# Destination rows of a graph network: one 64-row window per 1,024 edges with both fp16 halves stacked in one operand, loaded from a stored table

## The edit

The window becomes 64 nodes for each group instead of 128 for each pair. The two fp16 halves of its rows are stacked on the 128 partitions of one operand; the one-hot has a one in both halves, so one matmul a tile gives the sum that took two. The window's rows are no longer cut out by TensorE and copied by ScalarE: ScalarE's queue stores the table to DRAM once a stage (`store_windows`), and SyncE loads 2 x 64 rows a group at a start read from `first_i` (`load_w`), into four buffers. Scatters in layers 0 and 1 are 64 wide, start and stop in every group, and VectorE adds each group's window to the sums. The stored one-hots of the scatters have half the size. In layer 2 the nine terms of a message lie innermost in `yw`, so that the reduction reads them side by side. The path for unsorted edges, which these inputs don't take, is unchanged but for that layout.

```diff
     REST_T = (E - FULL * EC) % GT
-    WIN = 128
+    WIN = 64
     WIDTH = ROWS * BLOCKS
...
     ohx_dram = dram("onehots_x", [NG, 128, EC // 2], fp16)
-    ohm_dram = dram("onehots_m", [NG, 128, EC // 2], fp16)
+    ohm_dram = dram("onehots_m", [NG, 128, EC // 4], fp16)
+    tabA_dram = dram("table_a", [WIDTH, 2 * HID], fp16)
+    tabN_dram = dram("table_n", [WIDTH, 2 * F], fp16)
     tabB_dram = dram("table_b", [WIDTH, HID], fp32)
...
         zr = [sb(f"zr{b}", [128, GT, HID]) for b in range(2)]
-        yw = sb("yw", [128, GT, K2, F])
-        iota_i = yw[:, :, :, :].rearrange("p t k o -> p (t k o)")[:, 0:SPAN4].bitcast(i32)
+        yw_flat = sb("yw", [128, GT * F * K2])
+        yw = {k: yw_flat[:, 0:GT * F * k].rearrange("p (t o k) -> p t o k", o=F, k=k) for k in (K1, K2)}
+        iota_i = yw_flat[:, 0:SPAN4].bitcast(i32)
         msg = [sb(f"msg{b}", [128, GT, F]) for b in range(2)]
         parts = [sb(f"parts{b}", [128, GT, 2 * F + 1], fp16) for b in range(2)]
         spread = [sb(f"spread{b}", [128, GT, 128], fp16) for b in range(2)]
         spread7 = [oh[1][b][:, :, :].rearrange("p c e -> p (c e)")[:, 0:GT * 2 * Q7 * F]
                    .rearrange("p (t s q f) -> p t s q f", t=GT, s=2, f=F) for b in range(2)]
-        win = [sb(f"win{b}", [128, 2 * F], fp16) for b in range(2)]
+        win = [sb(f"win{k}", [128, F], fp16) for k in range(4)]
         P9 = 2 * F - 2 * HID
...
-        def start_of(eng, pair):
-
-            return eng.value_load(first_i[0:1, bass.ds(pair[0], 1)], min_val=0, max_val=WIDTH - WIN)
+        def start_of(eng, g):
+
+            return eng.value_load(first_i[0:1, bass.ds(g, 1)], min_val=0, max_val=WIDTH - WIN)
...
+            def load_w(turn, xbase, tab, f):
+
+                def load_group(g, b, pair):
+                    k = slot_of(b, pair)
+                    start = start_of(eng, g)
+                    if isinstance(g, int) and g == 0:
+                        eng.wait_ge(s_ta, (turn + 1) * 16)
+                    wait_reuse(eng, s_xg, xbase, g, 1, 4)
+                    for p in range(2):
+                        eng.dma_start(win[k][p * WIN:(p + 1) * WIN, 0:f],
+                                      tab[bass.ds(start, WIN), p * f:(p + 1) * f]).then_inc(s_lw[k], 16)
+                return load_group
+
             def load_m(sbase):
...
                     eng.wait_ge(s_di, 1)
-                    skewed(eng, [(0, wide(0, 1, 1, ND0)), (0, windowed), (3, store_x), (6, store_m)])
+                    skewed(eng, [(0, wide(0, 1, 1, ND0)), (0, windowed), (1, load_w(0, 0, tabA_dram, HID)),
+                                 (3, store_x), (6, store_m)])
                     for b in range(2):
                         eng.wait_ge(s_stx[b], NG * 8)
                         eng.wait_ge(s_stm[b], NG * 8)
                     with eng.Fori(0, ROUNDS - 1) as q:
                         eng.wait_ge(s_di, q * DENSE_PER_ROUND + (DENSE_PER_ROUND + 1))
                         base = q * NG + NG
-                        skewed(eng, [(0, load_by(base, ND0)), (0, load_x(base)), (2, load_m(base))])
+                        skewed(eng, [(0, load_by(base, ND0)), (0, load_x(base)),
+                                     (1, load_w(q + 1, base, tabA_dram, HID)), (2, load_m(base))])
                     skewed(eng, [(0, load_by(L1_BASE, (ND1, ND1))), (2, load_m(L1_BASE))])
-                    skewed(eng, [(0, load_x(L1_BASE))])
-                    skewed(eng, [(0, load_x(L2_BASE))])
+                    skewed(eng, [(0, load_x(L1_BASE)), (1, load_w(ROUNDS, L1_BASE, tabN_dram, F))])
+                    skewed(eng, [(0, load_x(L2_BASE)), (1, load_w(ROUNDS + 1, L2_BASE, tabN_dram, F))])
                 else:
...
-            def window_turns(table_done, free, fbase, per, two_f, turned=False):
-
-                def window_group(g, b, pair):
-                    if b:
-                        return
-                    start = start_of(eng, pair)
-                    if isinstance(g, int) and g == 0:
-                        eng.wait_ge(s_td, table_done * 4)
-                    gather_read(eng, free, fbase, g, per, turned)
-                    eng.matmul(bank[0][:, 0:two_f], tab_w[0:two_f, bass.ds(start, WIN)],
-                               ident16b[0:two_f, 0:two_f], start=True, stop=True).then_inc(s_wt, 2)
-                return window_group
-
-            def window_gathers(xbase, f, free, fbase, per, lbase, turned=False, more=(0, 0)):
+            def window_gathers(turn, f, free, fbase, per, lbase, turned=False, more=(0, 0)):
                 def gather_group(g, b, pair):
-                    eng.wait_ge(s_wc, xbase + g + (2 - b))
+                    k = slot_of(b, pair)
+                    eng.wait_ge(s_lw[k], loads_by(turn, g, k, 2))
                     if lbase is None:
                         eng.wait_ge(s_oh[0], g + 1)
                     else:
-                        eng.wait_ge(s_lx[slot_of(b, pair)], loads_by(lbase, g, slot_of(b, pair)))
-                    if b:
-                        gather_read(eng, free, fbase, g, per, turned)
-                    for k in range(more[b]):
-                        at = MORE_AT + k * HI * HID
-                        b_tile(b, k, bank[b][:, at:at + HI * HID])
+                        eng.wait_ge(s_lx[k], loads_by(lbase, g, k))
+                    gather_read(eng, free, fbase, g, per, turned)
+                    for n in range(more[b]):
+                        at = MORE_AT + n * HI * HID
+                        b_tile(b, n, bank[b][:, at:at + HI * HID])
                     if not more[b]:
                         lead(bank[b])
-                    from_x = oh[0][b][:, 0, :] if lbase is None else ohx8[slot_of(b, pair)]
+                    from_x = oh[0][b][:, 0, :] if lbase is None else ohx8[k]
                     for t in range(GT):
-                        for p in range(2):
-                            mm = eng.matmul(bank[b][:, t * f:(t + 1) * f], from_x[:, t * 128:(t + 1) * 128],
-                                            win[pair[1]][:, p * f:(p + 1) * f], start=p == 0, stop=p == 1)
+                        mm = eng.matmul(bank[b][:, t * f:(t + 1) * f], from_x[:, t * 128:(t + 1) * 128],
+                                        win[k][:, 0:f], start=True, stop=True)
                     mm.then_inc(s_xg, 1)
...
                     eng.wait_ge(s_lo, base + g + 1)
-                    if not b:
-                        wait_reuse(eng, s_ac, base, g, 1, 3)
+                    wait_reuse(eng, s_ac, base, g, 1)
                     if lbase is not None:
-                        lead(acc[pair[1]], not b)
+                        lead(acc[b])
                     to_m = ohm[b][:, :, 0:WIN] if lbase is None else ohm8[slot_of(b, pair)]
                     for t in range(GT):
-                        mm = eng.matmul(acc[pair[1]][0:m, 0:WIN], parts[b][:, t, p0:p0 + m], to_m[:, t, :],
-                                        start=b == 0 and t == 0, stop=b == 1 and t == GT - 1)
+                        mm = eng.matmul(acc[b][0:m, 0:WIN], parts[b][:, t, p0:p0 + m], to_m[:, t, :],
+                                        start=t == 0, stop=t == GT - 1)
                     mm.then_inc(s_sc, 1)
...
                     if windows:
-                        window_table(r, tabA, HID)
-                        skewed(eng, [(0, window_turns(r + 1, s_in, base, 1, 2 * HID)), (2, middle[1]),
+                        skewed(eng, [(2, middle[1]),
                                      (4, window_scatters(base, P9, 2 * HID + 1, lbase)),
                                      (0, rest_gathers(base, tabB, 4, lambda b: (2 + b,), MORE)),
-                                     (0, window_gathers(base, HID, s_in, base, 1, lbase, False, MORE)),
+                                     (0, window_gathers(r, HID, s_in, base, 1, lbase, False, MORE)),
                                      (1, middle[0])])
...
                 if windows:
-                    window_table(ROUNDS + 1, tabH, F)
-                    skewed(eng, [(0, window_turns(ROUNDS + 2, s_red, L3_BASE, 4, 2 * F)),
-                                 (1, window_gathers(L2_BASE, F, s_red, L3_BASE, 4, LOADS_3)),
-                                 (3, scatters7(OM3_BASE, NG))])
+                    skewed(eng, [(0, window_gathers(ROUNDS + 1, F, s_red, L3_BASE, 4, LOADS_3)),
+                                 (2, scatters7(OM3_BASE, NG))])
                     sums7(1)
...
                         y = banks[c % len(banks)][:, 0:per * k * F].rearrange("p (t k o) -> p t k o", k=k, o=F)
-                        eng.activation(yw[:, c * per:(c + 1) * per, k - 1, :], y[:, :, k - 1, :],
+                        eng.activation(yw[k][:, c * per:(c + 1) * per, :, k - 1], y[:, :, k - 1, :],
                                        ACT.Copy).then_inc(s_yb, 1)
...
-            def window_table(k, two_f):
-                for c in range(4):
-                    eng.wait_ge(s_tt, 4 * k + (c + 1))
```

(97 more changed lines are left out.)

## The computation

```python
h = relu(layernorm(x))
# layer 0, three rounds: gather both ends, a small network per edge, sum by destination, a network per node
e_in = concat([X[edge_dst], X[edge_src]]); msgs = mlp3(e_in)          # 32 -> 9 -> 9 -> 9
X = mlp3(concat([X, segment_sum(msgs, edge_dst)]))
# layer 1: 4 edge attributes, a 16x16 matrix per edge, mean by destination
msg = einsum('ei,eio->eo', v[src], (e @ enet_w.T + enet_b).reshape(-1, 16, 16))
# layer 2: 8 edge attributes and a bias; reads at the destination, adds at the source
transformed = einsum('ej,eij->ei', nodes[dst], (e8 @ kernel + bias).reshape(-1, 16, 16))
aggregated = segment_sum(transformed, src)
# layer 3: sum of h[dst] at the source, outer product with h[src], one product per node
messages = einsum('eu,ev,uvw->ew', h[src], h[dst], W_tp); out = segment_sum(messages, src) @ weight.T + bias
```

## The kernel as it stood

| | before |
|---|---|
| median of 3 runs | 3148.71 us (3141.43 to 3158.37) |
| profiled execution | 3168.77 us, span 3167.0 us |
| TensorE matmul busy, instructions | 2556.5 us (81%), 27,610 |
| TensorE weight load busy | 2029.6 us (64%) |
| VectorE busy | 2376.4 us (75%) |
| ScalarE busy | 860.2 us (27%) |
| GpSimd busy | 1623.3 us (51%) |
| chain that ended last | VectorE 10%: ohm L1662 6%, ohY L1650 4% |

### One profiled run, no edit

One profiled execution on the slowest core, in us unless ns is written; L12 is line 12 of the kernel. 1 busy time (PEld: TensorE's weight loads), 2 busy tenths in 40 slices (PEclk: granted clock), 3 DMA queues, 4 the chain that ended last, 5 costly groups with the idle time before them and its releaser, 6 DMA issues. The chain is left out here.

```text
span 3167.0 us, 91124 instructions
## 1 busy us (share of the span) xinstructions
PE 2556.5 (81%) x27610; PEld 2029.6 (64%) x27611; DVE 2376.4 (75%) x6524; ACT 860.2 (27%) x2563; POOL 1623.3 (51%) x1945
## 2 busy tenths in 40 slices
PE   0387888688888688887677877699999997999997
PEld 0376666577777577775566666566666665666666
DVE  3589898455555355554788787699999997999995
ACT  0166666322222122221111111122222222111111
POOL 3277777276776377773888887155555553000000
PEclk9889898587999699997999898699999998999997
DMA  6356666344554345553232232000000000111110
GB/s 78 59 158 175 165 172 166 72 105 106 118 120 107 63 115 123 118 120 69 65 70 69 70 70 57 12 22 20 22 22 22 20 22 16 32 31 31 31 31 6
DMA packets 300020, 233.63 MB, mean 74 GB/s; under 512 B 105740, under 2 KB 286892, under 8 KB 299948
## 3 DMA queue, kind: packets, MB, share of 16 engines
q1 hardware_dynamic: 251860, 225.94, 25.2%
q0 software_dynamic: 35296, 6.22, 5.5%
q10 hardware_dynamic: 12792, 0.55, 0.5%
HBM read 204.42 MB, written 28.11 MB: 73 GB/s over the span
## 5 line engine op out<-in xcount | busy, mean ns | idle before, releaser
L619 POOL DMA_INDIRECT g<-table_b,rows x765 | 776.7, 1015 | 203.1 <-issue 202.5
L915 PE MATMUL bank<-ohm,ohY 128*112 128x456 f16 x3264 | 671.3, 359 | 33.0 <-DVE ohY L1650 30.1
L915 PEld LDWEIGHTS bank<-ohm,ohY 128*112 128x112 f16 x3264 | 416.8, 130 | 243.0 <-DVE ohY L1650 32.4
L596 POOL TENSOR_TENSOR ohY<-parts,q7d 128x896 f16<-128x896 f16 x204 | 344.5, 1710 | 346.5 <-DVE parts L1640 346.5
L1662 DVE TENSOR_SCALAR ohm<-iota_m,m4s 128x456 f16<-128x456 f16 x1632 | 439.0, 413 | 19.3 <-PE bank L915 15.5
L765 PE MATMUL bank<-tabB,ohY 128*128 128x126 f16 x4896 | 403.7, 241 | 6.5 <-DVE ohY L1506 1.7
L765 PEld LDWEIGHTS bank<-tabB,ohY 128*128 128x128 f16 x4896 | 343.1, 104 | 45.9 <-issue 24.1
L619 POOL DMA_INDIRECT ohm<-table_h,rows x306 | 327.8, 1071 | 77.7 <-issue 74.5
L781 PE MATMUL bank<-tabH,ohY 128*128 128x224 f16 x2040 | 234.7, 276 | 127.6 <-DVE ohY L1506 118.3
L1529 DVE TENSOR_REDUCE g<-bank 128x36 f32<-128x504 f32 x306 | 206.7, 676 | 143.6 <-PE bank L765 143.5
L781 PEld LDWEIGHTS bank<-tabH,ohY 128*128 128x128 f16 x2040 | 200.2, 103 | 149.4 <-issue 125.9
(11 more groups left out here) (258 smaller groups left out, 3822.3 us busy)
## 6 DMA issues: line engine op xcount, KB each, us to landing
ohX<-onehots_x SPq DMA_DIRECT2D x408, 128.0 KB
ohX<-onehots_m SPq DMA_DIRECT2D x306, 128.0 KB
bcX<-rel_dst SPq DMA_DIRECT2D x102, 256.0 KB
bcY<-lo_src SPq DMA_DIRECT2D x155, 142.5 KB
bcY<-lo_src SPq DMA_DIRECT2D x103, 171.0 KB
bcX<-lo_src SPq DMA_DIRECT2D x100, 142.5 KB
onehots_x<-ohX SPq DMA_DIRECT2D x102, 128.0 KB
onehots_m<-ohX SPq DMA_DIRECT2D x102, 128.0 KB
```

The costliest lines, as they stand in the source:

```text
L596: ins = eng.tensor_tensor(spread7[b][:, :, p, :, :], parts[b][:, :, p * F:(p + 1) * F].unsqueeze(2).broadcast_to([128, GT, Q7, F]), q7s[:, ...
L619: eng.indirect_dma_start(dst[slot][:, t, :], None, tab[:, :], bass.IndirectOffsetOnAxis(at[:, b, t:t + 1], 0)) \
L915: mm = eng.matmul(acc[p][0:Q7 * F, 0:SPAN7], spread7[b][:, t, p, :, :].rearrange("p q f -> p (q f)"), ohm[b][:, t, 0:SPAN7], start=first a ...
```

## On the chip

Slower: a run takes 6.2% more time than it did.

The changed kernel takes 3360.8 us (median of 4 runs, 3358.07 to 3363.86), against 3146.4 us in the same series for the kernel before: a ratio of 1.0625 (95% interval 1.0574 to 1.0676), 6% slower. The forecast was 3030 us, a ratio of 0.963.

What follows compares the result with a forecast made beforehand. Bounds taken: GpSimd in the rounds and layer 1, VectorE and TensorE in layer 2, VectorE in layer 3. 3149 - 105 - 50 + 25 = 3019, with some left for couplings: 3030 us, range 2960 to 3100.

Steps and rivals of the forecast that it cites:

- GpSimd then sets the pace: Layer 0 rounds: with TensorE relieved, GpSimd's five gathers, about 7.2 us a pair, limit a pair of some 8 us.
- the way to slower: All five stages: small-row loads and register reads make SyncE or its queue 0.5 us a group late; 3200 us, slower 0.05.
- the sum of 3019 us: Whole kernel: 3149 less 105 (rounds) and 50 (layer 2), plus 25 (stage starts), before an allowance for couplings between engines.
- The gain on TensorE: Layer 0 rounds: about 1.6 us a pair off TensorE, about 0.7 reaching the end; 35 us a round, 105 in all.
- Layer 1: Layer 1: already paced by GpSimd's six gathers a pair, so no gain.
- Layer 2: Layer 2: VectorE and TensorE both full at 6.1 us a group; both relieved, 0.5 us of 102 groups, 50 us.
- The reduction: Layer 2, VectorE: reduction of 1,152 elements falls from 2.12 us to an estimated 1.4 us when they lie side by side.
- Layer 3: Layer 3: VectorE is never idle and gets nothing less to do, so no gain.
- The 5 us at the start of a stage: Start of each of five stages: window table stored behind the gather table, then a window loaded; about 5 us each, 25 us.

## Looking back

### Why the prediction was wrong

The prediction was 3030 us; the measured time is 3360.8 us. The main cause: SyncE's queue became the pace of the three rounds. Each group got a register read and two small loads on it, 2.34 us beside the 2.0 us of its four issues, while it had only 1.6 us of room; it then needed 4.6 us a group where the loop had run at 3.8 to 3.9. With this work alone added to the kernel before, and nobody waiting for it, the rounds grew by 82, 83 and 97 us; in the changed kernel by 86, 77 and 87 us. With two other issues a group moved from SyncE to ScalarE's queue in rounds 2 and 3, the changed kernel took 3148.6 us, 212 us less, and no window load was touched. With the register read alone replaced by arithmetic (other rows, as many loads), rounds 2 and 3 fell by 87 and 84 us.

**The step that failed** is "GpSimd then sets the pace" in the rounds. The forecast compared TensorE and GpSimd and never put SyncE's time for a group beside them. The rows to do so were in the trace of before: four issues in 2.0 us, then a wait for TensorE, 157 us in some 400. The added work was named only as the way to slower: SyncE late by 0.5 us a group in all five stages, 3200 us, and all of slower had a chance of 5%. (By that size, 0.5 us over 102 groups and five stages is 255 us, and on the sum of 3019 us it gives some 3270, not 3200.) It was 2.34 us, of which 0.7 to 0.8 us a group lay beyond the loop's old pace, 72 to 84 us a round, with some 6 us at the start of each; and it came in three stages. In layers 2 and 3 SyncE has room: before its loads there it waited 464 us for TensorE's window matmuls.

The Trainium skill, page "DMA: Bandwidth & Descriptors", section "Issuing engines are not separate DMA queues", says that issuing from several engines only saves the sequencer's time, "which is usually small relative to the DMA itself". The first half agrees with the traces: it was the queue's time alone that moving issues gave back. The second half is no guide here: the queue took 0.48 us for a load of 1.1 KB, and the first use of a pair came 2.57 us after its first issue (1246.99 to 1249.56), so the issue is the smaller part. Yet with nobody waiting for the loads, where their flight costs nothing, the rounds grew by as much: the issues and the read before them were the cost.

**The gain on TensorE** (1.6 us a pair removed, of which 35 us a round reach the end, since GpSimd's 7.2 us a pair is the floor) was right in kind. Where SyncE was relieved, rounds 2 and 3 took 415 and 410 us against 451 and 431 us, 36 and 21 us less, with GpSimd's gathers on the chain at 6.8 us a pair. The size is rough: in a kernel with the rounds of before unchanged they took 441 and 440 us. With round 1 relieved too the kernel took 3073 us, 0.9707 of the time before, not far from the forecast's 0.963. Round 1 then took 509 us, no less than in the two kernels with the old round 1 (492 and 508 us): there the gain didn't show, probably because the three issues moved to ScalarE held up the activations that TensorE waits for.

**Layer 1** was to stay as it was and became 33 us shorter. That appeared in all four kernels with 64-row windows (482 to 486 us) and in none of the three others (514 to 518 us). GpSimd was busy 34 us less there with as many instructions (349 against 383 us): its gathers took 987 ns in the mean in place of 1071 ns. Since in the kernel before its work, its issue gaps (78 us) and its wait for the table (47 us) fill the 515 us but for some 8, this fits the 33 us. Why the gathers are shorter was not tried; it stays open.

**Layer 2** was to gain 50 us and give 5 back; it gained 31 us. The reduction came out as estimated, 1353 ns for 1.4 us (the forecast names no row for its 1.4), and alone it was worth 5 us of layer 2: TensorE was as full as VectorE, and VectorE's wait for the scatters rose from 6 to 44 us in 300. So the other 26 us came only with TensorE's lighter groups as well; these alone were not tried. Here only the size was off: 0.3 us a group reached the end, not 0.5.

**Layer 3** was to grow by the 5 us of its start alone: it grew by 3 us. The 5 us at the start of a stage were right in size where it was looked at: in the third round the first sum of both sides came 22 us after the stage began, in the kernel before 16 us after it.

**The granted clock** fell in the rounds from means of 0.85 to 0.91 to means of 0.64 to 0.68, so TensorE spent more of them at the lower of its two levels (1.2 in place of 2.4 GHz), and 16 matmuls that gather on the source side took 1.86 us there, 1.19 us at the higher one. It is a consequence: with SyncE relieved and the same matmuls it was back at 0.87, and no slower matmul could hold up SyncE, which waited for nobody. What TensorE did in these rounds was to stand idle more: busy 71 to 73% of a round, 79 to 82% before. It was not the wait for windows alone: in the kernel before with SyncE's work added, where no matmul needed a loaded window, the clock fell too, to 0.72 to 0.76.

### What to carry to other kernels

Count the issuing queue like an engine: issues, register reads and address work a loop turn, from the timeline, against the turn's length; a tiny load (1.1 KB, 0.48 us) costs its queue no less than a large one (128 KB, 0.36 us). Before work is moved from a computing engine to a DMA, set the time that it adds to that queue against what the queue waits for in a loop turn (here 2.34 against 1.6 us): if it is more, the loop takes its pace from the queue, and no engine looks full. When two engines are equally full, a faster one gives next to nothing until the other is relieved.

### What the runs showed of the hardware

- On SyncE two window loads with addresses from a register took 1.14 us, and about 1.0 us lay before them with the register read from SBUF; with the start computed instead, the gap was 0.2 to 0.35 us, and a group took 3.8 us in place of 4.6. Loads of 128 KB took 0.36 us to issue.
- The reduction over nine terms took 2120 ns when they lay 64 bytes apart in SBUF and 1353 ns side by side. The multiply that reads PSUM in steps of 64 bytes after the change, and side by side before it, took 413 and 422 ns: no cost of the step there.
- The Trainium skill, page "SBUF — State Buffer", section "Door 1: The DMA port swizzle", gives SBUF lines of 16 bytes, with a penalty for each access that crosses to a new one. The reduction's two times agree with it; no other step was tried.
- The store of the window table, right behind that of the gather table, held ScalarE's queue for 4.83 to 5.23 us in the three rounds, where the first took 0.27 to 0.55 us. In layer 2, where it has no other store before it, it took 0.28 us.
